# Wider attention instructions with stages further apart, and changes to buffers and order in the expert stage

### What does this kernel compute?

```python
# attention: 32 heads of 64, "stick-breaking" weights, strictly causal
q, k, v = (split_heads(xn @ W.T) for W in (Wq, Wk, Wv))
z = einsum('bhid,bhjd->bhij', q, k) / sqrt(64)
mask = tril(ones((l, l)), k=-1)
lom = where(mask, -softplus(z), 0.0)
s = flip(cumsum(flip(lom, -1), -1), -1) - lom          # sum over later keys
att = where(mask, exp(log_sigmoid(z) + s), 0.0)
o = einsum('bhij,bhjd->bhid', att, v)
attn = o.merge_heads @ Wo.T
# experts: 32 experts, 4 of them for each token, all weights factored by rank 128
tw, ti = top_k(softmax(xn @ gate_w.T), 4);  tw = tw / tw.sum(-1)
expert(e) = we[:, None] * ((silu(rg @ Ug.T @ Cg.T) * (ru @ Uu.T @ Cu.T)) @ Rd.T @ Ud.T @ Cd.T)
shared    = (silu(xn @ sRg.T @ sUg.T @ sCg.T) * (xn @ sRu.T @ sUu.T @ sCu.T)) @ sRd.T @ sUd.T @ sCd.T
out = x + attn + sum_e expert(e) + shared
```

### What does the change do?

In attention, the z of both heads now lies in one PSUM tensor of four banks, and each of the Exp, the three steps of `weigh` and `att` is one instruction for both heads. Each loop turn k now does Exp and `weigh` of group k, Ln and suffix of k-1, y and `att` of k-2, and `out` of k-3; there are still three `e` buffers. In the expert stage, slot rows go from 260 to 288 elements, there are four staging buffers for scattered rows instead of two, three lanes of expert weights instead of four, and some waits of TensorE move to their readers. The projections of the first head pair go into the list of the expert stage, behind the value projection, and their weights are loaded there. Some waits and loads at the start are reordered.

```diff
-NLANE, PERLANE = 4, 16
-XW = 260
+NLANE, PERLANE = 3, 21
+XW = 288
 XW2 = XW // 2
+FF_BYTES = 69056
...
+    for n in range(32):
+        put(first + 256 * 4 // 3 + 1 + n, 4, ("first", n // 4, n % 4))
...
+    pz = nc.alloc_psum_tensor("pz", [128, 2048], F32)
     pL = nc.alloc_psum_tensor("pL", [128, 1024], F32)
     po = nc.alloc_psum_tensor("po", [128, 512], F32)
     pq = nc.alloc_psum_tensor("pq", [128, 512], F32)
-    zp1 = nc.alloc_psum_tensor("zp1", [128, 1024], F32)
-    bank = [zp0.ap()[:, 0:512], zp0.ap()[:, 512:1024], pL.ap()[:, 0:512], pL.ap()[:, 512:1024], po.ap(), pq.ap(),
-            zp1.ap()[:, 0:512], zp1.ap()[:, 512:1024]]
+    bank = [pz.ap()[:, 512 * i:512 * i + 512] for i in range(4)]
+    bank += [pL.ap()[:, 0:512], pL.ap()[:, 512:1024], po.ap(), pq.ap()]
     pair_L = pL.ap()
-    bank_L = [bank[2], bank[3]]
+    bank_L = [bank[4], bank[5]]
     bank_bf = [b.bitcast(BF16) for b in bank]
-    zpair = [zp0.ap(), zp1.ap()]
-    G_BANK, U_BANK, V_BANK, D_BANK, RING = (0, 1), (2, 3), 4, 5, (6, 7)
+    G_BANK, U_BANK, RING, V_BANK, D_BANK = (0, 1), (2, 3), (4, 5), 6, 7
+    O_BANK, Q_BANK = 6, 7
...
+    s_r = ExitStack()
+    t_yst = [None, None] + [sb(f"yst{i}", [128, H], F32, s_r) for i in (2, 3)]
+    s_r.close()
...
+    sb("pad", [128, FF_BYTES // 2 - NHC * S], BF16, s_a2)
...
-    t_e = [[sb(f"e{i}{h}", [128, 2 * QT], BF16, s_a2) for h in "AB"] for i in range(3)]
+    t_e = [sb(f"e{i}", [128, 4 * QT], BF16, s_a2) for i in range(3)]
...
+    def gu_read(n):
+
+        o = max(i for i, u in enumerate(UNITS) if step0[u] <= n)
+        if n == step0[UNITS[o]] + NSTEP[UNITS[o]] - 1:
+            return s_dn, o + 1
+        return s_gud, n + 1 - o
...
+    def sp_read(k):
+
+
+        if groups[k][2] == 0:
+            return s_tri, k + 1
+        return s_spu, k + 1 - sum(g[2] == 0 for g in groups[:k])
...
+        def piece(hp, c, part):
+            n = hp * NCHUNK + c
+            i, nt = divmod(c, 4)
+            if part == 0:
+                if n:
+                    pe.wait_ge(s_pe_, n)
+                else:
+                    pe.wait_ge(s_ve, 64)
+                if nt == 0:
+                    pe.wait_ge(s_w[i], 16 * (hp + 1))
+            for hc in range(4 * part, 4 * part + 4):
+                mm = pe.matmul(bank[V_BANK] if hp == 0 else bank[Q_BANK], t_w[i][:, hc * 128:(hc + 1) * 128],
+                               t_xnF[:, hc * S + nt * QT: hc * S + (nt + 1) * QT],
+                               start=(hc == 0), stop=True, skip_group_check=(hc != 0))
+            if part == 3:
+                mm.then_inc(s_pf, 1)
...
-                if s == NSTEP[u] - 1:
-                    mm.then_inc(s_dn, 1)
-                    pe.wait_ge(s_dn, o + 1)
-                    pe.nop().then_inc(s_gud, 1)
-                else:
-                    mm.then_inc(s_gud, 1)
+                mm.then_inc(s_dn if s == NSTEP[u] - 1 else s_gud, 1)
...
+            elif item[0] == "first":
+                piece(0, item[1], item[2])
...
-                pe.wait_ge(s_eB, k)
+                pe.wait_ge(s_e, k)
             for ab in range(2):
                 for hs in range(2):
                     p0 = 64 * hs
-                    mm = pe.matmul(zpair[hs][:, 512 * ab + c0:512 * ab + QT],
+                    mm = pe.matmul(bank[2 * hs + ab][:, c0:QT],
...
+            if c0 and k:
+                pe.wait_ge(s_y2, k)
...
         feed_forward_done(pe)
-        for c in range(NCHUNK):
-            for part in range(4):
-                piece(0, c, part)
         z(0)
-        for k in range(K + 1):
+        for k in range(K + 3):
+            if (k, 0) in slots:
+                piece(*slots[k, 0])
+            if 3 <= k:
+                out(k - 3)
             if k + 1 < K:
                 z(k + 1)
-            if (k, 0) in slots:
-                piece(*slots[k, 0])
-            if k and groups[k - 1][2]:
-                carry(k - 1)
             if (k, 1) in slots:
                 piece(*slots[k, 1])
-            if k:
-                out(k - 1)
-            if k < K:
-                suffix(k)
-                if groups[k][2] == 0:
-                    pe.wait_ge(s_tri, k + 1)
-                    pe.nop().then_inc(s_spu, 1)
+            if 2 <= k < K + 2 and groups[k - 2][2]:
+                carry(k - 2)
+            if 1 <= k < K + 1:
+                suffix(k - 1)
...
-        act.wait_ge(s_const, NCONST)
...
-        def e_of(k, hs):
+            elif item[0] == "first" and item[2] == 3:
+                evict(item[1])
+
+
+        def e_of(k):
             c0 = groups[k][3]
             act.wait_ge(s_z, k + 1)
             if k >= 3:
                 act.wait_ge(s_o, k - 2)
-            act.activation(t_e[k % 3][hs][:].rearrange("p (t q) -> p t q", t=2)[:, :, c0:],
-                           zpair[hs].rearrange("p (t q) -> p t q", t=2)[:, :, c0:],
-                           AF.Exp).then_inc((s_eA, s_eB)[hs], 1)
+            act.activation(t_e[k % 3][:].rearrange("p (c q) -> p c q", c=4)[:, :, c0:],
+                           pz.ap().rearrange("p (c q) -> p c q", c=4)[:, :, c0:], AF.Exp).then_inc(s_e, 1)
 
         def ln_of(k):
             c0 = groups[k][3]
             sp = t_sp[k % 3][:].rearrange("p (t q) -> p t q", t=2)[:, :, c0:]
-            act.wait_ge(s_t, 2 * k + 2)
+            act.wait_ge(s_t, k + 1)
             act.activation(sp, sp, AF.Ln, bias=1.0).then_inc(s_n, 1)
...
-        for c in range(NCHUNK):
-            evict(c)
-        e_of(0, 0)
-        e_of(0, 1)
-        for k in range(K):
-            if k + 1 < K:
-                e_of(k + 1, 0)
+        for k in range(K + 2):
+            if k < K:
+                e_of(k)
             if (k, 0) in done:
                 evict(done[k, 0])
-            ln_of(k)
+            if 1 <= k <= K:
+                ln_of(k - 1)
             if (k, 1) in done:
                 evict(done[k, 1])
-            if k + 1 < K:
-                e_of(k + 1, 1)
+            if 2 <= k:
+                y_of(k - 2)
             if (k, 2) in done:
                 evict(done[k, 2])
...
+    def y_buffer(n):
+
+        return n % 2 if n < 16 else n % 4
+
     def y_stored(n):
 
-        return (s_yst[n % 2], 16 * (n // 2 + 1)) if n < 16 else (s_ysc[n % 2], 16 * ((n - 16) // 2 + 1))
+        return (s_yst[n % 2], 16 * (n // 2 + 1)) if n < 16 else (s_ysc[n % 4], 16 * ((n - 16) // 4 + 1))
+
+    def y_before(n):
+
+        before = [k for k in range(n) if y_buffer(k) == y_buffer(n)]
+        return before[-1] if before else None
 
     def copy_y(eng, u, i, b, done_sem):
 
 
         n = y_rows(u, i)
-        slot = n % 2
-        if n >= 2:
-            eng.wait_ge(*y_stored(n - 2))
+        slot = y_buffer(n)
+        if y_before(n) is not None:
+            eng.wait_ge(*y_stored(y_before(n)))
+        elif n < 2:
+            eng.wait_ge(s_init, 32 * 16)
         else:
-            eng.wait_ge(s_init, 32 * 16)
+            for k in range(2):
+                eng.wait_ge(s_scat[k], 16 * 2 * NT)
...
-        def weigh(k, hs, n):
+        def weigh(k, n):
             hp, qt, g, c0 = groups[k]
-            e = t_e[k % 3][hs][:].rearrange("p (t q) -> p t q", t=2)
-            cap = t_cap[:].rearrange("p (t q) -> p t q", t=2)
-            v.wait_ge((s_eA, s_eB)[hs], k + 1)
+            e = t_e[k % 3][:].rearrange("p (h t q) -> p h t q", h=2, t=2)
+            ht = t_e[k % 3][:].rearrange("p (c q) -> p c q", c=4)
+            cap = t_cap[:].rearrange("p (t q) -> p t q", t=2).unsqueeze(1).to_broadcast([128, 2, 2, 256])
+            v.wait_ge(s_e, k + 1)
             if g == 2 * qt:
-                v.tensor_tensor(e[:, :, 0:256], e[:, :, 0:256], cap, op=ALU.min)
-                ins = v.tensor_scalar(e[:, :, 256:QT], e[:, :, 256:QT], EXPCAP, None, op0=ALU.min)
+                v.tensor_tensor(e[:, :, :, 0:256], e[:, :, :, 0:256], cap, op=ALU.min)
+                ins = v.tensor_scalar(ht[:, :, 256:QT], ht[:, :, 256:QT], EXPCAP, None, op0=ALU.min)
             elif c0:
-                ins = v.tensor_tensor(e[:, :, 256:QT], e[:, :, 256:QT], cap, op=ALU.min)
+                ins = v.tensor_tensor(e[:, :, :, 256:QT], e[:, :, :, 256:QT], cap, op=ALU.min)
             else:
-                ins = v.tensor_scalar(t_e[k % 3][hs][:], t_e[k % 3][hs][:], EXPCAP, None, op0=ALU.min)
+                ins = v.tensor_scalar(t_e[k % 3][:], t_e[k % 3][:], EXPCAP, None, op0=ALU.min)
             ins.then_inc(s_vec, 1); n += 1
             v.wait_ge(s_vec, n)
-            v.scalar_tensor_tensor(e[:, 1, c0:QT], e[:, 0, c0:QT], 1.0, e[:, 1, c0:QT],
+            v.scalar_tensor_tensor(e[:, :, 1, c0:QT], e[:, :, 0, c0:QT], 1.0, e[:, :, 1, c0:QT],
                                    op0=ALU.add, op1=ALU.mult).then_inc(s_vec, 1); n += 1
-            if k >= 3 and hs == 0:
-                v.wait_ge(s_spu, k - 2)
+            if k >= 3:
+                v.wait_ge(*sp_read(k - 3))
             v.wait_ge(s_vec, n)
```

(142 more changed lines are left out.)

### What does the profiler show before the change?

How to read it: one execution, slowest core, us unless ns; L and a number is a source line. 1 busy time by engine, 2 the same in 40 slices (tenths; PEclk the granted TensorE clock), 3 DMA queues, 4 the chain that set the end, 5 groups by cost and what they waited for, 6 DMA issues and landing times.

```text
span 3155.0 us, 46151 instructions; the slowest of 8 cores (3037.4 to 3155.0 us)
## 1 busy us (share of the span) xinstructions
PE 2278.7 (72%) x11844; PEld 944.6 (30%) x11844; DVE 1935.2 (61%) x3889; ACT 1826.3 (58%) x2479; POOL 529.4 (17%) x547
## 2 busy tenths in 40 slices
PE   3614858878687877557777777777777777766998
PEld 2401324444344444212222222222222222221443
DVE  3602635544344544238888888888888888888010
ACT  3502635545455555337877777877778777787000
POOL 2071023333333333200000000000000000000000
PEclk8857989989899999789999999999999999986999
DMA  9624375676864566496345453254442355431344
GB/s 196 203 62 87 154 181 126 160 159 164 186 160 117 158 143 168 62 112 102 45 79 87 81 85 52 46 87 87 81 78 46 58 87 87 81 61 20 59 76 80
DMA packets 225081, 328.29 MB, mean 104 GB/s; under 512 B 138377, under 2 KB 185782, under 8 KB 200208
## 3 DMA queue, kind: packets, MB, share of 16 engines
q0 software_dynamic: 155984, 258.09, 43.9%
q1 hardware_dynamic: 68848, 67.25, 7.1%
HBM read 365.78 MB, written 270.73 MB: 202 GB/s over the span
## 4 chain that ended last, share of the span: by engine, by line
PE 35%; DVE 27%; issue 16%; DMA 10%; ACT 8%; another core or an unknown queue 3%; DVEq 1%; ACTq 0%; POOL 0%; POOLq 0%; SPq 0%; PEldq 0%
DMA scr_y<-yst,xt 6%; PE pq L627 5%; PE po L611 5%; PE zp L721 4%; PE pL L721 4%; PE zp L598 3%; PE po L680 3%; ACT y L812 2%; PE pL L655 2%; PE pq L554 2%; DMA wq<-WqT 2%; PE zp L534 2%; PE zp L643 2%; PE pL L540 2%
## 5 line engine op out<-in xcount | busy, mean ns | idle before, releaser
L999 DVE TENSOR_TENSOR gu<-g,pL 128x512 bf16<-128x512 bf16 x466 | 302.1, 650 | 552.8 <-ACT g L768 338.9
L768 ACT ACTIVATE g<-zp 128x512 bf16<-128x512 f32 x466 | 260.8, 566 | 314.4 <-PE zp L534 178.9
L864 ACT ACTIVATE yst<-zp,xt 128x512 f32<-128x512 f32 x378 | 259.0, 689 | 251.7 <-PE zp L598 146.1
L812 ACT ACTIVATE y<-pL 128x1024 bf16<-128x1024 f32 (+1 forms) x320 | 300.6, 940 | 156.6 <-PE pL L655 154.8
L805 ACT ACTIVATE sp<-sp 128x1024 bf16<-128x1024 bf16 (+1 forms) x320 | 311.0, 972 | 67.2 <-DVE sp L1053 64.8
L627 PE MATMUL pq<-xnF,wq 128*128 128x512 bf16 x1024 | 293.2, 419 | 56.5 <-DMA wq<-WqT 42.0
L611 PE MATMUL po<-wv,xnF 128*128 128x512 bf16 x1024 | 280.4, 399 | 61.8 <-DMA wv<-WvT 22.2
L598 PE MATMUL zp<-cd,zd 128*128 128x512 bf16 x504 | 198.9, 395 | 102.8 <-ACT yst L864 67.5
L627 PE MATMUL pq<-xnF,wk 128*128 128x512 bf16 x1024 | 260.3, 381 | 3.5 <-ACT k L789 2.5
L643 PE MATMUL zp<-q,k 64*128 64x512 bf16 (+1 forms) x1280 | 192.4, 379 | 42.0 <-PE pL L655 12.2
L655 PE MATMUL pL<-sp,tri 128*128 128x512 bf16 (+1 forms) x640 | 189.8, 380 | 12.3 <-ACT sp L805 12.3
(11 more groups left out here) (200 smaller groups left out, 4408.4 us busy)
## 6 DMA issues: line engine op xcount, KB each, us to landing
out<-scr_y POOLq DMA_DIRECT2D x64, 1024.0 KB, 18.9
x<-x SPq DMA_DIRECT2D x16, 1024.0 KB, 5.7
out<-yst SPq DMA_DIRECT2D x16, 1024.0 KB, 3.8
out<-x POOLq DMA_DIRECT2D x16, 1024.0 KB, 36.0
out<-ost POOLq DMA_DIRECT2D x16, 1024.0 KB, 8.4
scr_slots<-zrow SPq DMA_DIRECT2D x32, 260.0 KB, 8.1
wv<-WvT POOLq DMA_DIRECT2D x4, 2048.0 KB, 22.5
scr_v<-vst SPq DMA_DIRECT2D x64, 128.0 KB
```

The source lines that it names most:

```text
L768: act.activation(t_g[n % 4][:, 0:W], bank[G_BANK[n % 2]][:, 0:W], AF.Silu).then_inc(s_g, 1)
L812: act.activation(t_y[k % 2][:].rearrange("p (t q) -> p t q", t=2)[:, :, c0:], pair_L.rearrange("p (t q) -> p t q", t=2)[:, :, c0:], AF.Exp ...
L864: eng.activation(dst, bank[b], AF.Copy, scale=wt).then_inc(s_ringa, 1)
L999: v.tensor_tensor(t_gu[k % 4][:, 0:W], t_g[k % 4][:, 0:W], bank[U_BANK[k % 2]][:, 0:W], op=ALU.mult).then_inc(s_gu, 1)
```

### How long did it take before?

| what | value |
|---|---|
| time, median of 3 (lowest to highest) | 3130.39 us (3130.09 to 3136.32) |
| the profiled execution's own time | 3156.57 us |
| its span on the slowest core (core 5) | 3155.0 us |
| spans of all cores | 3037.4 to 3155.0 us |
| first and last z matmul (L643) | 1364.3 and 2904.9 us |
| busy in 400 to 1180 us (780 us): PE, DVE, ACT | 592.3, 365.0, 387.8 us |
| busy in 1400 to 2200 us (800 us): PE, DVE, ACT | 603.7, 686.3, 629.5 us |
| granted clock in 1400 to 2200 us, as a share of full speed | 0.96 |
| whole span, busy: PE, DVE, ACT, POOL | 72%, 61%, 58%, 17% |

### What happened to the run time?

The edit cost 28.7% of the run time.

The changed kernel takes 4040.32 us (median of 4 runs, 4021.52 to 4058.66) against 3132.51 us before (4 runs beside it). That is 908 us slower. In some runs the cores of one die show a lower clock and take a little longer; medians take in such slow runs, while every ratio here is of the other runs alone. The ratio is 1.287, with a 95% interval of 1.281 to 1.292. The profiled execution took 4021.52 us and its span is 4020.0 us.

A forecast was written before the change was run, and what follows sets the result against it. Attention, bound by a closed loop of Exp, weigh, att and out in series, was to set the end: 3130 + 550 for attention - 85 outside it, about 3600 us, range 3460 to 3710 us.

The forecast's parts named there:

- the direction: Whole kernel: slower, chance 0.94; within 0.2% 0.01, faster 0.05.
- the closed loop: Attention: Exp of k needs out of k-3, hence att of k-3, weigh of k-1 and Exp of k-1.
- the length of the loop: Attention: 7.0 us for a full group, 6.65 us on average, against 4.92 us before.
- The price of that chain: Attention: Exp, weigh, att, out, gaps and three hand-overs in series take 7.0 us for a full group.
- The lengths of the joined instructions: Attention: double Exp about 1.87 us, weigh 0.69 + 1.22 + 0.69, att 1.22.
- The strongest other side: If the loop is looser, attention runs at ScalarE and VectorE load, near 4.1 us a group: about 2790 us; faster 0.05.
- The gains outside attention: Outside attention: projections about 35 us, start 15, ScalarE's waits for scattered rows 30 to 40; -85 us.

### Why the prediction had the direction and the closed loop right, and the length of the loop wrong

**The main cause.** Three `e` buffers are too few for stages that now stand three turns apart. Exp of a group overwrites the buffer that `out` of the group three back must first have read, and in each turn `out` comes last in TensorE's list and Exp first in ScalarE's. So each turn runs in series instead of overlapping, and a group takes 7.81 us instead of 4.77. With a fourth buffer and nothing else altered, a group took 4.44 us and the kernel 2916.76 us instead of 4040.32.

**That the loop closes** was read from the order of the code and the waits: Exp, `weigh`, `att`, `out`, next Exp. Right: Exp waited 1160.5 us for `out` in the trace after, in 314 of 320 groups, where no such wait stood before. The price of that chain was right too: the full turns in which `out` waited for `att` took 7.0 us on average, as predicted. But there were only 28 turns in which it did, of the 256 in 1500 to 3500 us.

**The lengths of the joined instructions** were taken from the slope between two widths. They were right within 0.02 us: Exp 1.88 us, the product and `att` 1.22 each, the limit and the sum 0.70 and 0.69. The page "VectorE: DVE Perf Modes" of the Trainium skill, in its section on the TRN2 errata, says that VectorE pays a fixed cost for each instruction, which a wide tile pays once, and gives 693 ns for a bf16 copy of 2048 elements; the limit of 2048 elements took 698 ns here, so the trace agrees.

**The step that failed** was "one turn is Exp, weigh, att and out in series, whatever the engines' loads", with `out` at 0.64 us as the only work of TensorE in it. That is one arm of the loop; the second was left out. z of the next group also waits for Exp of this one, and so do Ln and y, which stand behind Exp in ScalarE's list; carry waits for y. Only behind z, quarters, carry and suffix does TensorE's list come to `out`. In most turns it was this arm that ended last: in 204 of 256, `att` had been done for more than 0.3 us when `out` began. TensorE was busy for 1274.56 / 256 = 4.98 us in a turn, waited 1.96 us for Exp and 0.79 us for y, and 0.08 us for all else, which is the whole of the 7.81 us. The predicted average of 6.65 us for a group was a lower bound, not the length. The prediction put attention at 550 us longer; it was 988. (For the kernel before it counted 4.92 us a group, where its own first line has 4.8; by the trace attention took 1555 us, 4.86 us a group, so little of the miss lies there.)

**The clock was the second half of the same miss.** It stood at 0.96 in attention before and at 0.71 after: a mix of its two levels, 1.2 and 2.4 GHz. Each turn has the same matmuls, about 18, and now holds 2.75 us of waits for Exp and y, so that TensorE went from 4537 / 1200 = 3.8 to 4600 / 2000 = 2.3 matmuls per microsecond:

```profile
1500.00:2700.00 1200.00, 906.32 (x4537) 283.09 (x4535) 1031.34 (x2165) 943.10 (x1107) 80.75 (x85) 0.96 0.42 71
...
1500.00:3500.00 2000.00, 1274.56 (x4600) 378.08 (x4600) 939.65 (x1124) 926.42 (x870) 90.16 (x91) 0.71 0.26 45
```

The first line is the kernel before, the second the kernel after; columns are the stretch, its length, busy us and number of instructions of TensorE's matmuls and weight loads, VectorE, ScalarE and GpSimd, then clock, DMA share, GB/s. The prediction took all lengths from rows at 0.96. At the lower level a quarter takes 1.85 us instead of 1.03 and carry 1.01 instead of 0.59, and these lie on the arm that had been left out, so the waits bring the clock down and the low clock lengthens the turn. With eight matmuls on zero weights in four of five turns, added where TensorE waits for Exp and adding nothing to the result, the clock came back to 0.94 for about 1000 us. A group took 6.94 us there, and the kernel with more work took 3809.72 us, 231 us less (one run). Of the 7.81 - 6.65 = 1.16 us by which a group was mis-sized, 0.87 went away with the higher clock. The remaining 0.29 us was not taken apart; `out` waited for `att` in 33 of 72 turns there, and in about half TensorE's arm still ended last. The page "TensorE: Matmul & The Clock Gate" of the Trainium skill says in its Part 1 that the throttled state is the default and activity releases it. The trace agrees: the clock went from 0.96 to 0.71 when TensorE came to wait in each turn.

**It isn't the quarters right in front of `out`.** With all quarters moved from there to behind z, a group still took 7.63 us at a clock of 0.78 (3963.9 us in all, one run). In 80 of 131 turns `out` then waited for `att`, and y came later, behind ScalarE's waits for finished quarters. How much the quarters cost in either place stays open.

**The strongest other side**, 2790 us at 4.1 us a group if the loop were slack, did not occur, but it was the right price for a slack loop, roughly: with four buffers the kernel took 2916.76 us and a group 4.44 us, with VectorE and ScalarE busy for 82% and 81%.

**The gains outside attention** were put at 85 us. Attention started 122 us earlier (1242.3 instead of 1364.3 us). But the weights of the second head pair then arrived late: TensorE waited 56.8 us for them behind the first z, where the kernel before lost about 27 us between its first z and the end of its own wait for these weights. That leaves about 90 us, so the sum of this term was right. Which of the parts outside attention (staging buffers, wider slot rows, three lanes, early projection) gave how much was not tried one by one. By the traces, the last gate matmul of the experts starts at 1223.6 instead of 1294.2 us, and attention starts 19 us behind it instead of 70.

**Width needs the spacing.** With wide instructions in the old order, a group took 4.98 us against 4.77 before, and the kernel 3099.94 us, 2% less than before, with attention itself 96 us longer: the joined instructions freed ScalarE and VectorE, but Ln, suffix sum and y stood in series in most turns (y waited for the suffix sum in 171 of 201). With the spacing and a fourth buffer the same wide instructions took 4.44 us a group. Spacing with narrow instructions was not tried.

### What carries over to other kernels?

Whoever moves the stages of a software pipeline further apart has to count the buffers again: a buffer that is filled in turn k and last read in turn k + d needs d + 1 copies if the reader comes behind the writer of the next turn, or writer and reader run in series. Follow each ring of waits through the program order of every engine it touches, and add up not only the instructions that the ring names but everything that stands ahead of them in that engine's list; the longest such arm is the period. Where the sum gives TensorE long waits, take its lengths from rows at the lower clock as well.

### What did the runs show of the hardware that was not expected?

The granted clock fell far although TensorE still read as 64% busy (1274.56 of 2000 us; before, 906.32 of 1200 us, 76%, at 0.96), part of that busy time being matmuls stretched by the low clock itself. With 2350 matmuls in 1000 us it stood at 0.78 in one order of the quarters, and with 4600 in 2000 us at 0.71 in the other, so nearly the same rate of matmuls got different clocks. In the kernel with eight added matmuls in most turns it held 0.94 on the slowest core until about 2500 us and then fell to 0.82 and 0.77, with the same program. Two other cores stood at 0.77 and 0.78 in 1500 to 2000 us and at 0.94 and 0.95 in the 500 us after that. In the output projection of this run, where TensorE was busy all the time, the clock stood at 0.81 on the slowest core, against 1.00 in the kernel after. Why was not found.
